# Blank rows by two indirect DMAs, and one modulation product spread by DMA, in an attention + mixture-of-experts kernel

## The diff under test

The rows for 128 x 4 modulation values of all four batches come from one product with 4 output rows (before TensorE's filler transposes in the opening), clamped there by VectorE on 4 partitions, written to DRAM by ScalarE's queue and read back with a broadcast to 128 partitions; the four rounds "M", their copies and the two clamps over 128 partitions are gone. Blank rows are written by GpSimd in two indirect DMAs, at tiles 12 and 13 (one row for each index, then 8 rows, the second after the first has landed); unused tiles point at fixed rows behind the slots, which SyncE blanks early.

```diff
 UNUSED = E
+BLANK_ROWS = P * E // P
-MODS = {(0, "a"): 0, (1, "a"): 1, (1, "b"): 2, (2, "a"): 3}
-BLANKS = 10
+BLANKS = 12
...
 # SyncE
+            sp.wait_ge(s("blank_ready"), 1)
+            sp.dma_start(slots_dram[NSLOT:].rearrange("(t p) r -> p t r", p=P),
+                         blank[:]...to_broadcast([P, UNUSED, ROW])).then_inc(s("blank_tiles"), 16)
...
                 if t == FULL:
-                    sp.wait_ge(s("blanks_written"), 16 * E)
+                    sp.wait_ge(s("blank_tiles"), 16)
+                    sp.wait_ge(s("blanks_written"), 32)
...
-            def write_blanks():      # at tile 10: 8 value loads and 8 DMAs
...
+            sp.wait_ge(s("m_filled"), NTH[("P", B - 1, 5)] + 1)
+            sp.dma_start(blank_rows..., blank[:]...to_broadcast([P, BLANK_ROWS, ROW])).then_inc(s("blank_filled"), 16)
 # GpSimd
+                    if n == BLANKS:
+                        pool.wait_ge(s("blank_filled"), 16)
+                        pool.wait_ge(s("route_blanks"), 1)
+                        nc.gpsimd.indirect_dma_start(out=slots_dram, out_offset=...blank_i[:, 0:1],
+                            in_=blank[:], in_offset=None).then_inc(s("blanks_written"), 16)
+                    if n == BLANKS + 1:
+                        pool.wait_ge(s("blanks_written"), 16)
+                        nc.gpsimd.indirect_dma_start(out=slot_runs, out_offset=...blank_i[:, 1:2],
+                            in_=blank_rows, in_offset=None).then_inc(s("blanks_written"), 16)
 # ScalarE
+            act.wait_ge(s("mod_row_mm"), 1)
+            nc.scalar.activation(mod_r, ps_t[0:B, 4:8], ACT.Copy).then_inc(s("mod_row_taken"), 1)
-                if kind == "M":      # four times, 128 x 512
-                    nc.scalar.activation(mod_b[:, who], ps_m[:], ACT.Copy).then_inc(s("m_freed"), 1)
...
+                if n == 5:           # behind projection 5 of batch 0
+                    act.wait_ge(s("mod_row_ready"), 1)
+                    act.dma_start(mod_dram, mod_r).then_inc(s("mod_out"), 16)
+                    if n == 0:       # behind attend 0
+                        act.wait_ge(s("mod_out"), 16)
+                        act.dma_start(mod_b[:], mod_dram...to_broadcast([P, B * 4 * D])).then_inc(s("mod_in"), 16)
 # VectorE
-                if i == GATE_A_STEP: # step 3
-                    clamp(mod_b[:, :, 0], sgn_b)
-                if i == GATE_B_STEP: # step 5
-                    nc.vector.tensor_scalar(mod_b[:, :, 2], mod_b[:, :, 2], 1.0, None, ALU.add)
-                    clamp(mod_b[:, :, 3], sgn_b)
+                if i == GATE_STEP:   # step 3
+                    dve.wait_ge(s("mod_in"), 16)
...
-            for b in range(B):
-                ins = nc.vector.tensor_scalar(c_rep[:, b], ones[:], c_silu[:, b:b + 1], None, ALU.mult)
+            # between projections 2 to 4 of batch 0: five operations on mod_r, 4 partitions x 128 or 256
+            # (1 + cb, then the clamp of both gates), the last one .then_inc(s("mod_row_ready"), 1)
 # TensorE
+            nc.tensor.matmul(ps_t[0:B, 4:8], c_silu[:], wmod_sb[:, 2:6], start=True, stop=True).then_inc(s("mod_row_mm"), 1)
-                if kind == "M":
-                    ins = nc.tensor.matmul(ps_m[:], c_rep[:, who], wmod_sb[:, 2:6], start=True, stop=True)
```

More of the change, by code:

```diff
@@ L77 @@
 X1_STEP = 4
-GATE_A_STEP, GATE_B_STEP = X1_STEP - 1, X1_STEP + 1
-MODS = {(0, "a"): 0, (1, "a"): 1, (1, "b"): 2, (2, "a"): 3}
+GATE_STEP = X1_STEP - 1
 COUNTED = {0: 14, 1: 22, 2: 26, 3: 30}
@@ L129, in rounds_of @@
         return MOVED[i, where]
-    if (i, where) in MODS:
-        return ("M", MODS[i, where], 0)
     r = (ROUNDS_A if where == "a" else ROUNDS_B).get(i % TPB)
@@ L260, in build @@
         h_f = sb("h_f", [P, 2, GQ * P])
-        h_hi = sb("h_hi", [P, SEQ], F32R)
-        h_lo = sb("h_lo", [P, SEQ], F32R)
+        h_parts = sb("h_parts", [P, 2, SEQ], F32R)
+        h_hi, h_lo = h_parts[:, 0], h_parts[:, 1]
         qk = sb("qk", [P, 2, 4, SEQ], F32R)
@@ L274, in build @@
         wmod_sb = early[:, 3 * D:9 * D].rearrange("p (j f) -> p j f", j=6)
-        c_rep = early[:, 9 * D:(9 + B) * D].rearrange("p (b f) -> p b f", b=B)
+        mod_r = early[0:B, 9 * D:13 * D].rearrange("p (j f) -> p j f", j=4)
+        sgn_r = early[0:B, 13 * D:15 * D].rearrange("p (j f) -> p j f", j=2)
         o_gated = sb("o_gated", [P, GQ, D])
@@ L294, in build @@
         count = sb("count", [P, E])
-        blank_i = sb("blank_i", [P, E], I32)
+        blank_at = sb("blank_at", [P, E])
+        blank_sel = sb("blank_sel", [P, E])
+        blank_t = sb("blank_t", [P, E])
+        blank_j = sb("blank_j", [P, 1])
+        blank_f = sb("blank_f", [P, 3])
+        blank_i = sb("blank_i", [P, 2], I32)
         upto_n = sb("upto_n", [P, LEVELS + 1, E])
@@ L298, in build @@
         end_t = sb("end_t", [P, 1 + LEVELS * E])
-        shift = sb("shift", [P, LEVELS, E])
+        shift = sb("shift", [P, LEVELS * E + 1])
         step = sb("step", [P, LEVELS * E])
@@ L329, in w1_of @@
             return w1_early[:, t % W1_BUF] if t < W1_DMA else w1_t[:, t % 3]
+        blank_rows = h_parts[:].rearrange("p a b -> p (a b)")[:, 0:BLANK_ROWS * ROW].bitcast(F32)
         gT = probs[:, :, 0:HID]
@@ L335, in build @@
         h2T = sb("h2T", [P, GQ * P])[:]
-        sgn_b = h2T.rearrange("p (b d) -> p b d", b=B)
         dst_f = sb("dst_f", [P, BATCH])
         dst_i = sb("dst_i", [P, YBUF, 1], I32)
-        slots_dram = nc.dram_tensor("slots", (NSLOT, ROW), F32, kind="Internal").ap()
+        slots_dram = nc.dram_tensor("slots", (NSLOT + UNUSED * P, ROW), F32, kind="Internal").ap()
+        slot_runs = slots_dram.rearrange("(n j) r -> n (j r)", j=BLANK_ROWS)
         w1_dram = nc.dram_tensor("w1_biased", (E * P, HID + HB), F32, kind="Internal").ap()
+        mod_dram = nc.dram_tensor("mods", (B, 4 * D), F32, kind="Internal").ap()
         y_dram = nc.dram_tensor("pairs", (PAIRS + ALL_TILES * P, D), F32, kind="Internal").ap()
         S = {n: sem(n) for n in (
-            "ident_ready w_loaded x_first x_loaded c_loaded qkv_bias_loaded router_loaded c_rep_ready wmod_loaded "
+            "ident_ready w_loaded x_first x_loaded c_loaded qkv_bias_loaded router_loaded wmod_loaded mod_row_mm mod_row_taken mod_row_ready mod_out mod_in "
             "w1_loaded w1_joined w1_written w1_in_0 w1_in_1 w1_in_2 w1_in_3 w1_in_4 w1_in_5 w1_in_6 w2_loaded bias_loaded "
@@ L350, in build @@
             "choice_made weight_sub weight_exp route_slots route_blanks diag_ready route_tiles blank_ready "
-            "blanks_written placed_first placed_last x_in_0 x_in_1 x_in_2 x_in_3 x_in_4 x_in_5 x_in_6 x_in_7 x_in_8 "
+            "blank_filled blank_tiles blanks_written placed_first placed_last x_in_0 x_in_1 x_in_2 x_in_3 x_in_4 x_in_5 x_in_6 x_in_7 x_in_8 "
             "xT_mm xT_ready hid_mm tile_weights gelu_ready "
@@ L410, in _ @@
             sp.dma_start(b1_cols[:], b1.rearrange("e (j p) -> p (e j)", p=P), allow_slow_non_contiguous=True).then_inc(s("bias_loaded"), 16)
+            sp.wait_ge(s("blank_ready"), 1)
+            sp.dma_start(slots_dram[NSLOT:].rearrange("(t p) r -> p t r", p=P),
+                         blank[:].rearrange("p (o r) -> p o r", o=1).to_broadcast([P, UNUSED, ROW])).then_inc(s("blank_tiles"), 16)
             sp.wait_ge(s("w1_joined"), 1)
@@ L417, in load_row @@
             def load_row(t):
-                return sp.value_load(row_i[0:1, t:t + 1], min_val=0, max_val=NSLOT - P)
+                return sp.value_load(row_i[0:1, t:t + 1], min_val=0, max_val=NSLOT + (UNUSED - 1) * P)
             def load_w1(t):
@@ L463, in store @@
                 sp.dma_start(out_t[:, a:a + n], x_sb[:, a:a + n]).then_inc(s("out_done"), 16)
-            def write_blanks():
[L467 to L473, removed]
+            sp.wait_ge(s("m_filled"), NTH[("P", B - 1, 5)] + 1)
+            sp.dma_start(blank_rows.rearrange("p (n r) -> p n r", r=ROW),
+                         blank[:].rearrange("p (o r) -> p o r", o=1).to_broadcast([P, BLANK_ROWS, ROW])).then_inc(s("blank_filled"), 16)
             for t in range(W1_BUF):
@@ L486, in _ @@
                     load_w1(n + W1_BUF - 1)
-                if what == "tile" and n == BLANKS:
-                    write_blanks()
                 if what == "tile":
@@ L531, in _ @@
             nc.gpsimd.iota(iota_p[:], [[FULL, 2]], base=0, channel_multiplier=1, **f)
+            nc.gpsimd.iota(blank_at[:], [[-P // E, E]], base=0, channel_multiplier=1, **f)
             nc.gpsimd.iota(first_e[:], [[REGION, E]], base=0, channel_multiplier=0, **f)
@@ L538, in _ @@
             nc.gpsimd.iota(h2[:, :, D:D + 1], [[TOPK * P, NT], [1, 1]], base=0, channel_multiplier=TOPK, **f)
+            link(nc.gpsimd.memset(blank_sel[:], 1.0))
+            n = P // E
+            link(nc.gpsimd.affine_select(out=blank_sel[:], in_=blank_sel[:], compare_op=ALU.is_ge, fill=0.0, base=0,
+                                         pattern=[[-n, E]], channel_multiplier=1))
```

(83 more changed lines are left out.)

## What the kernel has to compute

```python
mod = (silu(c) @ wmod).reshape(4, 6, 1, 128)      # c: 4 x 128, one row for each batch
sa, ca, ga, sb, cb, gb = (mod[:, n] for n in range(6))
ga, gb = ((2 * (g >= 0) - 1) * maximum(abs(g), 0.25) for g in (ga, gb))
h = layernorm(x) * (1 + ca) + sa                  # x: 4 x 1024 x 128
x = x + ga * attention(h, Wq, bq, Wk, bk, Wv, bv) # one head of 128, softmax over 1024 keys
h = layernorm(x) * (1 + cb) + sb
# router: softmax over 8 experts, the best 2 of them for each row
# expert: gelu(h @ w1[e] + b1[e]) @ w2[e] + b2[e], hidden size 512
x = x + gb * sum_over_best_2(weight * expert(h))
```

## Baseline

| what | value |
|---|---|
| time, median of 3 (lowest to highest) | 346.25 us (345.76 to 346.33) |
| the profiled execution: its own time, its span | 347.96 us, 346.0 us |
| busy: PE, DVE, ACT, POOL | 92%, 72%, 57%, 52% |
| the four modulation products (L1227), copies (L660) | 18.2 to 26.4 us; 4 copies of 0.60 us |
| blanks issued by SyncE (L472), 8 DMAs | 214.56 to 223.35 us |
| TensorE between 220 and 230 us | busy 4.63 of 10.00 us |
| 8 matmuls of one tile (L1323), usual | 0.89 us |
| first transposes (L1307) after the gap in TensorE | 228.87, 232.55, 235.34 us, then one each 1.90 us |
| end of the last expert product | 333.93 us |

### One profiled run, no edit

How to read it: one execution, slowest core, us unless ns; L and a number is a source line. 1 busy time by engine, 2 the same in 40 slices (tenths; PEclk the granted TensorE clock), 3 DMA queues, 4 the chain that set the end, 5 groups by cost and what they waited for, 6 DMA issues and landing times.

```text
span 346.0 us, 8781 instructions
## 1 busy us (share of the span) xinstructions
PE 318.3 (92%) x2494; PEld 299.0 (86%) x2494; DVE 247.8 (72%) x903; ACT 195.9 (57%) x517; POOL 179.4 (52%) x192
## 2 busy tenths in 40 slices
PE   7899999999998989999999999859999999999970
PEld 6757899978988779999999998859999999999960
DVE  5988898997887977899868567414444445889754
ACT  2456644466434375345557656516767677887850
POOL 5023004142028657167763647777798777455560
PEclk9999999999999999999999999969999999999995
DMA  7499000004201001015540656462212336665523
GB/s 197 123 295 255 2 0 3 0 3 161 85 1 34 31 0 56 11 39 155 168 104 16 174 141 181 128 152 79 83 41 71 96 87 207 194 191 155 171 82 115
DMA packets 40654, 35.34 MB, mean 102 GB/s; under 512 B 9264, under 2 KB 33072, under 8 KB 40608
## 3 DMA queue, kind: packets, MB, share of 16 engines
q1 hardware_dynamic: 35232, 25.60, 26.9%
q0 software_dynamic: 4320, 8.92, 7.6%
q10 hardware_dynamic: 1056, 0.26, 0.3%
HBM read 20.64 MB, written 14.12 MB: 100 GB/s over the span
## 4 chain that ended last, share of the span: by engine, by line
PE 64%; DVE 20%; issue 4%; DMA 4%; POOL 2%; SPq 2%; ACT 1%; DVEq 0%; POOLq 0%
PE ps_s L1323 16%; PE ps_t L1340 15%; PE ps_o L1250 10%; PE ps_t L1264 5%; PE ps_s L1158 3%; PE ps_s L1160 3%; PE ps_s L1159 3%; DVE nmax L992 2%; PE ps_s L1307 2%; DVE h_f L815 2%; DMA xs<-slots 2%; DVE h L762 2%; PE ps_m L1211 1%; POOL slots L579 1%; SPq L471 1%
## 5 line engine op out<-in xcount | busy, mean ns | idle before, releaser
L602 POOL DMA_INDIRECT pairs<-pT,dst_i x71 | 69.7, 982 | 34.8 <-DVE pT L1094 21.8
L579 POOL DMA_INDIRECT slots<-h,slot_i x64 | 62.3, 974 | 34.3 <-issue 17.9
L710 ACT ACTIVATE probs<-ps_s,w_t 128x128 f32<-128x128 f32 x220 | 62.7, 368 | 28.8 <-DVE w_t L1064 16.8
L1340 PE MATMUL ps_t<-w_sb,probs 128*128 x568 | 76.2, 278 | 1.2 <-DVE pT L1094 0.7
L1340 PEld LDWEIGHTS ps_t<-w_sb,probs 128*128 128x128 f32 x568 | 70.0, 194 | 1.7 <-issue 1.6
L1250 PE MATMUL ps_o<-v_sb,pT 128*128 128x128 f32 x512 | 62.6, 276 | 1.5 <-DVE x_sb L860 0.9
L1250 PEld LDWEIGHTS ps_o<-v_sb,pT 128*128 128x128 f32 x512 | 60.5, 192 | 3.9 <-DVE x_sb L860 1.7
L1323 PE MATMUL ps_s<-xT,w_t 128*128 128x128 f32 x440 | 59.8, 280 | 0.0
L1323 PEld LDWEIGHTS ps_s<-xT,w_t 128*128 128x128 f32 x440 | 55.2, 197 | 0.0
L674 ACT ACTIVATE probs<-ps_s,nmax 128x1024 f32<-128x1024 f32 x32 | 35.6, 1112 | 34.6 <-DVE nmax L992 33.2
L1094 DVE TENSOR_TENSOR pT<-ps_t,b_bc 128x128 f32<-128x128 f32 x71 | 20.7, 291 | 47.8 <-PE ps_t L1340 40.0
(11 more groups left out here) (182 smaller groups left out, 468.1 us busy)
## 6 DMA issues: line engine op xcount, KB each, us to landing
xs<-slots SPq DMA_DIRECT2D x71, 65.0 KB, 2.6
qk<-w_biased SPq DMA_DIRECT2D x16, 258.0 KB, 3.3
pT<-pairs SPq DMA_DIRECT2D x7, 512.0 KB, 4.3
w_biased<-w_sb SPq DMA_DIRECT2D x1, 2064.0 KB, 7.1
w_sb<-in_L_ffn_w_dram SPq DMA_DIRECT2D x1, 2048.0 KB, 14.3
out_dram<-x_sb SPq DMA_DIRECT2D x7, 256.0 KB
x_sb<-in_L_attn_x_dram SPq DMA_DIRECT2D x3, 512.0 KB, 3.8
pairs<-pT,dst_i POOLq DMA_INDIRECT x71, 3.2
```

Source lines behind the costliest of these rows:

```text
L579: nc.gpsimd.indirect_dma_start(out=slots_dram, out_offset=bass.IndirectOffsetOnAxis(ap=slot_i[:, k, first + t:first + t + 1], axis=0), in_ ...
L602: nc.gpsimd.indirect_dma_start(out=y_dram, out_offset=bass.IndirectOffsetOnAxis(ap=dst_i[:, u, 0:1], axis=0), in_=y_sb[:, u], in_offset=No ...
L710: ins = nc.scalar.activation(gT[:, t % 2, j * P:(j + 1) * P], ps_h(t)[:, j * P:(j + 1) * P], ACT.Gelu_apprx_tanh, bias=w1_of(t)[:, HID + j ...
L1340: ins = nc.tensor.matmul(ps_y(t - 1), gT[:, (t - 1) % 2, j * P:(j + 1) * P], w[:, bass.ds(at + j * D, D)], start=(j == 0), stop=(j == HB - 1))
```

## Measured

Slower: a run takes 0.95% more time than it did.

The changed kernel takes 349.78 us (median of 4, 348.99 to 350.81) against 346.24 us for the kernel before on the same chip: the ratio is 1.0095, with a 95% interval of 1.0052 to 1.0138. It is slower by about 3.3 us by the ratio, 3.5 us by the medians. The forecast was 344.8 us, in a range of 340.0 to 348.0, and faster. Times in this document are medians of executions in the chip's usual state; one execution each of the kernels of experiments 4 and 6 (547.4 and 353.78 us), in its slower state, is left out.

The account below looks back on a forecast made before the run. The prediction took the kernel as bound by TensorE, except where it stands still. From 346.25 us, 3 off for the opening and 1.8 added at tile 47 gave 345.0; it predicted 344.8 us, range 340.0 to 348.0.

Parts of the forecast that it names:

- The old stop of TensorE goes: At 223.59 us, TensorE's 5.4 us wait for tile loads behind SyncE's blank DMAs and 2.7 us at lower clock vanish.
- The gain is given back at tile 47: Two DMAs in GpSimd's queue move the first read of pairs by 2.8 us, past 2.2 us slack; TensorE waits there.
- The size of what is given back: At tile 47: 0.6 us later, 1.5 back for a tile further, 2.7 for the clock, about +1.8 us in sum.
- The use of the data: At tile 47, the read of pairs lands at 291.4 us instead of near 288.6, so its use comes 0.6 us later.
- Being a tile further: At the tile 47 wait, TensorE is a tile further on, which gives 1.5 us back.
- The clock: Behind the wait at tile 47, TensorE runs at a lower clock, costing 2.7 us.
- low case: If the wait at tile 47 is shorter than thought, or the clock stays up, the kernel ends near 341 us.
- The opening: Steps 0 to 3: 3.5 us of TensorE and 1 to 2 us waits go, 1.2 us added; net gain about 3.
- The rival of the forecast: Broadcast lands late behind weight loads, opening gains nothing, full +1.8 stands: 348.0 us; slower by over 0.2% given 0.25.

Follow-up runs that it names:

- experiments 4 and 6: 4: kernel before with GpSimd's power replaced by a product, 346.19 us; 6: kernel before with two more indirect DMAs of GpSimd, 349.01 us.

## Review

### Why the prediction was wrong

The main cause is this: the two indirect DMAs stand in GpSimd's queue, and in this kernel the queue has no pause between the last scatters and the 39th send of result rows, on which the first read of `pairs` depends. They take 2.5 us of it. The data had about 2 us to spare at its first use, at tile 47, so TensorE, 7.8 us ahead by then, stops there for 7.4 us, and then runs at the lower clock, which cost 2.9 us. With the blank rows' part of the change alone the kernel took 351.49 against 346.13 us, more than the whole loss. Adding two such DMAs to the kernel before, with SyncE's blank writes left as they were, made it slower too, by a ratio of 1.0094 (1.0051 to 1.0138), where the change has 1.0095 (349.78 against 346.24 us).

**The old stop of TensorE goes: right.** The forecast was that the stop of 5.4 us at tile 19, and the 2.7 us at the lower clock behind it, would vanish. They did: TensorE was busy for 10.00 of 10.00 us there, and tile 51 came 7.8 us earlier, where tile 18, ahead of the old stop, had come 0.2 us later. A cost that the forecast left out lies ahead of it: VectorE's seven operations for the indices made TensorE wait 1.87 us instead of 0.74 at 214 us. It took no part in the loss.

**The gain is given back at tile 47: right in mechanism.** The forecast was that SyncE's first read of `pairs` would be issued about 2.8 us later by GpSimd's queue, and that TensorE would wait for it at tile 47. The read went from 284.29 to 287.30 us. Taking GpSimd's power of 10.65 us out of the changed kernel took the wait away and gave 340.71 us; taking it out of the kernel before gave 346.19 against 346.63 us, no change clear of noise. With the power out of both, the change is worth about 5 us (ratios 0.9841 and 0.9986 to the kernel before), which is the gain that the queue hides. In the kernel before, the data lay ready only about 2 us ahead of its use (by the landing time of such reads, some 4 us). So even without the two DMAs little of the stop at tile 19 could have been won with the first use at tile 47: by an estimate from the terms below, those 2 us and 0.8 for being a tile further, less the 2.9 us of the clock if TensorE stopped there long enough. No run tested that.

**The size of what is given back: wrong, and this is the first step that failed.** The forecast summed what is left of the wait at tile 47 to +1.8 us: the data's use 0.6 us later, 1.5 us won back because TensorE is a tile further, 2.7 us for the clock. Measured at tile 53, and beside an opening that had brought 1.0 us by then, it was +3.5 us. The terms, from the two traces:

- The use of the data came 0.4 us later on the clock of the profile (291.27 against 290.84), so 1.4 us later beside the opening's gain, not 0.6. From the start of the 39th send to the read it took 4.4 us (282.91 to 287.30), against 3.1 us before (281.15 to 284.29): the forecast had moved the queue by the two DMAs, rightly (2.8 us), and taken the landing as it was. Why the send landed later stays open; with the blank rows alone it landed in 4.07 us too, with two DMAs more in the kernel before in 2.98 us.
- Being a tile further gave back 0.8 us, not 1.5. From the use of the data to the transpose of tile 52 it took 3.3 us before and 3.6 us after, of which 1.2 us is the lower clock. ScalarE does its own first share of the combine, then the next copy and the gelu of tile 48, before TensorE has anything to multiply: 291.27 to 293.01 us.
- The clock cost 2.9 us: 1.2 us in the first eight products (2.07 us) and 1.7 us in the tile behind them, whose eights took 1.71 us where 0.89 is usual. The forecast of 2.7 was right. Its low case does not follow from its terms, though: with the clock up they give 345.0 - 2.7 = 342.3 us, not 341.

1.4 - 0.8 + 2.9 is the 3.5 us measured.

**The opening: wrong by the larger amount, and the second step that failed.** The forecast was 3 us of net gain. The trace shows 1.0 us at the last scatter. The rounds and clamps gave back 2.8 us behind the first scores, where the forecast had 4.5 to 5.5 in products and waits: without TensorE's products the chain of waits goes through VectorE alone from 20.24 to 29.46 us, busy 9.63 of 10.00 us between 20 and 30 us, so what TensorE saves there is hidden. And the new work ahead of the first scores cost 1.8 us, not 1.2: VectorE's five operations lie between its parts of the projections, and TensorE's first scores wait for the last projection (18.55 against 16.74 us). The modulation alone measured 345.69 against 346.13 us, ratio 0.9984 with an interval of 0.9955 to 1.0013, so its gain of about 1 us is read from the traces, not from the times (there the last scatter starts 0.8 us earlier).

**The rival of the forecast: not what happened.** It had the broadcast of the modulation rows land late behind the weight loads, and 348.0 us. The broadcast did take 9.4 us to land, from 21.5 us on, but the first user of it, at about 31 us, waited for it by 0.5 and 1.3 us in two of the other kernels with the new opening, whose last scatters still started 0.8 and 0.7 us earlier than before, and by nothing in the changed kernel's own trace.

**The sum.** -1.0 for the opening and +3.5 for the wait give +2.5 us at tile 53; the last product ends 2.9 us later and the span is 3.1 us longer; where these last 0.6 us come from was not followed. The forecast had -3 and +1.8. Both terms erred towards faster, and the range of 340.0 to 348.0 us did not hold 349.78.

The clock behind a stop fits what the Trainium skill says ("TensorE: Matmul & The Clock Gate", Part 1, "What's actually happening"): "the default state is throttled, and activity releases the throttle." Here the granted clock was 0.74 on average over 280 to 300 us, a stretch with a stop of 7.4 us, and 1.00 over the same stretch of the kernel before. The same eight products took 1.71 us at 1.2 GHz behind the stop and 0.89 us at 2.4 GHz.

### What to carry to other kernels

Before work is moved to another engine's queue to free a stop, follow that queue forward to the next thing that depends on it, and count its slack there: here it was 2 us, and 2.5 us were put in. A stop of TensorE ahead of such a point may be nearly free, as here, since the later wait would take the same time; estimate the gain from the slack of the slowest queue, and not from the length of the stop. When the slack is gone, the place of the first use in program order is a cheap handle: using the same late data six tiles later, with GpSimd's work untouched, made the changed kernel 5.3 us faster (344.53 us, a ratio of 0.9950 to the kernel before), though it seems to have crowded the end.

### What was not expected of the hardware

- GpSimd's power of 128 x 64 elements took 10.6 us, and the product of the same operands 0.33 us.
- An indirect DMA took GpSimd 0.96 us whether each of its 128 rows has 520 bytes or 4,160; with 0.30 us between two of them the queue moved at 1.26 us for each. The larger one landed in 4.0 us, the smaller in 2.4 us; beside eight other blank DMAs a small one took 5.1 us.
- The second blank DMA waits for the landing of the first; the two write some of the same rows. The Trainium skill ("DMA: Bandwidth & Descriptors", "Two DMAs through the same engine are not ordered") says that for a dependent DMA the issuing engine must wait on the first one's semaphore, and that the same queue is no substitute. In the changed kernel this wait cost nothing, with two sends between; where the landing was slower, it cost 1.6 us. Both write the same blank values there, so whether this kernel needs the wait is open: no run here tried it without.
